# Four exponentials from one difference, turned norms and output products in other places (third layer); sums copied earlier (first layer)

## What was changed

In the third layer VectorE writes one difference, `gap = k - pmax(before)`. ScalarE makes `-argument` of each of the four exponentials as a relu of `gap` with a bias and a sign, then exponentiates. `xnT` of the next group is turned ahead of the down product and copied by ScalarE alone; the output product of the group before stands behind unit 5, and `r` behind it; reciprocals, gating, `add("o")` and the measuring move to later places on VectorE. In the first layer `lc` is copied between the gates, without waiting for `all`, and `shares()` runs ahead of the chunks. New small columns: `fade = exp(time_decay)`, `wdec = -fade`, `minus_first = -time_first`.

```diff
 # layer0, ScalarE
+        def within_sums(g):
+            jobs.wait_filled(act, 0, ("sums", g))
+            nc.scalar.activation(lc[:, :, :].rearrange("p c h -> p (c h)"), jobs.bank(("sums", g))[:, 0:256],
+                                 ACT.Copy).then_inc(lc_ready.sem, 1)
         def block_sums(g):
-            jobs.wait_filled(act, 0, ("all", g))
-            jobs.wait_filled(act, 0, ("sums", g))
             bank = jobs.bank(("sums", g))
-            nc.scalar.activation(lc[:, :, :].rearrange("p c h -> p (c h)"), bank[:, 0:256], ACT.Copy).then_inc(
-                lc_ready.sem, 1)
...
+            jobs.wait_filled(act, 0, ("all", g))
             nc.scalar.activation(total[:, :, :].rearrange("p c h -> p (c h)"), jobs.bank(("all", g))[:, 0:256],
...
-        for u in range(SHARED):
-            gate(0, u)
+        gate(0, 0)
+        gate(0, 1)
+        within_sums(0)
+        gate(0, 2)
+        gate(0, 3)
         for g in range(GROUPS):
             if g > 0:
                 in_proj(g, 0)
                 square(g - 1, NCH - 1)
+                within_sums(g)
             block_sums(g)
 # layer0, VectorE
         dispatch()
+        shares()
         for g in range(GROUPS):
...
-                if (g, c) == (0, 0):
-                    shares()
 # layer2, TensorE
+        turn(0, "xnT", xn)
         for g in range(groups):
-            pe.wait_ge(xn_ready.sem, xn_ready.done(g))
-            turn(g, "xnT", xn)
...
             hidden(g, 2)
-            if g > 0:
-                output(g - 1)
             hidden(g, 3)
             time_mix(g, 0, "k", w.k)
             time_mix(g, 1, "v", w.v)
-            time_mix(g, 2, "r", w.r)
             hidden(g, 4)
             hidden(g, 5)
+            if g > 0:
+                output(g - 1)
+            time_mix(g, 2, "r", w.r)
+            if g + 1 < groups:
+                pe.wait_ge(xn_ready.sem, xn_ready.done(g + 1))
+                turn(g + 1, "xnT", xn)
             down(g)
 # layer2, ScalarE, after k and v
+            silu(g, 4)
+            silu(g, 5)
+            act.wait_ge(gap_ready.sem, gap_ready.done(g))
...
+            for pair in (((c1, 1.0, lambda k: fade[:, k:k + 1]), (c2, -1.0, lambda k: wdec[:, k:k + 1])),
+                         ((e1, 1.0, lambda k: col("time_first", k)), (e2, -1.0, lambda k: minus_first[:, k:k + 1]))):
+                if g > 0 and pair[0][0] is e1:
+                    jobs.wait_filled(act, 0, ("o", g - 1, GT // 2 - 1))
+                for buf, sign, bias in pair:
+                    for k in range(DK):
+                        nc.scalar.activation(buf[:, k, :], gap[:, k, :], ACT.Relu, bias=bias(k), scale=sign)
+                act.drain()
+                for buf, sign, bias in pair:
+                    nc.scalar.activation(buf[:, :, :], buf[:, :, :], ACT.Exp, scale=-1.0).then_inc(exp_ready.sem, 1)
...
-            silu(g, 4)
-            silu(g, 5)
-            for n, buf in enumerate((c1, c2, e2, e1)):
-                act.wait_ge(arg_ready.sem, arg_ready.done(g, n))
-                nc.scalar.activation(buf[:, :, :], buf[:, :, :], ACT.Exp).then_inc(exp_ready.sem, 1)
             if g + 1 < groups:
+                take_xnT(g + 1)
                 norm_again(g + 1)
 # layer2, VectorE: exponents, after the scan of pmax
-            for k in range(DK):
-                nc.vector.scalar_tensor_tensor(out=c1[:, k, :], in0=pmax[:, k, 0:GROUP], scalar=wdec[:, k:k + 1],
-                                               in1=pmax[:, k, 1:], op0=ALU.add, op1=ALU.subtract)
...
-            nc.vector.tensor_tensor(e1[:, :, :], pmax[:, :, 0:GROUP], q[:, :, :], ALU.subtract).then_inc(
-                arg_ready.sem, 1)
+            nc.vector.tensor_tensor(gap[:, :, :], kk[:, :, :], pmax[:, :, 0:GROUP], ALU.subtract).then_inc(
+                gap_ready.sem, 1)
 # layer2, VectorE: order of a group
         for g in range(groups):
-            if g > 0:
-                invert(0)
             hidden(g, 0)
-            if g > 0:
-                invert(1)
             hidden(g, 1)
-            if g > 0:
-                gated(g - 1)
...
+            if g > 0:
+                invert(0)
             hidden(g, 3)
             if g > 0:
-                add("o", g - 1)
-                measure_next(g - 1)
+                invert(1)
+                dve.drain()
+                gated(g - 1)
             exponents(g)
...
             hidden(g, 5)
+            if g > 0:
+                add("o", g - 1)
+                measure_next(g - 1)
             sums(g)
-            if g == 0:
-                statistics(2)
-                statistics(3)
+            if g < 2:
+                statistics(g + 2)
             quotient(g)
             if g + 1 < groups:
-                take_xnT(g + 1)
                 add("down", g)
```

More of the change, by code:

```diff
@@ L1984, in layer2 @@
     x2 = part[:, :, :].rearrange("p a n -> p (a n)").rearrange("p (t d) -> p t d", t=GT)
-    q = step = part
+    gap = step = part
     mixed = sb("mixed", [P, 3, DK, GROUP])
     wdec = sb("wdec", [P, DK])
+    fade = sb("fade", [P, DK])
+    minus_first = sb("minus_first", [P, DK])
     kk = sb("kk", [P, DK, GROUP])
@@ L1995, in layer2 @@
     e2 = sb("e2", [P, DK, GROUP])
-    c1, c2, c2v = mixed[:, 0, :, :], mixed[:, 1, :, :], mixed[:, 2, :, :]
+    c1, c2, c2v = mixed[:, 0, :, :], mixed[:, 1, :, :], kk
     rw = e1
@@ L2003, in layer2 @@
     names = []
+    names += [("xnT", 0, k) for k in range(DK)]
     for g in range(groups):
-        names += [("xnT", g, k) for k in range(DK)]
         names += [(name, g, u) for u in (0, 1) for name in ("g", "u")]
-        names += [("x2T", g, k) for k in range(DK)] + [("g", g, 2), ("u", g, 2)]
+        names += [("x2T", g, k) for k in range(DK)] + [(name, g, u) for u in (2, 3) for name in ("g", "u")]
+        names += [(name, g, n) for name in ("k", "v") for n in range(DK)]
+        names += [(name, g, u) for u in (4, 5) for name in ("g", "u")]
         if g > 0:
             names += [("o", g - 1, t) for t in range(GT // 2)]
-        names += [("g", g, 3), ("u", g, 3)]
-        names += [(name, g, n) for name in ("k", "v", "r") for n in range(DK)]
-        names += [(name, g, u) for u in (4, 5) for name in ("g", "u")]
+        names += [("r", g, n) for n in range(DK)]
+        if g + 1 < groups:
+            names += [("xnT", g + 1, k) for k in range(DK)]
         names += [("down", g, t) for t in range(GT // 2)]
@@ L2023, in layer2 @@
     x2_ready = Event(sem("l2_x2_ready"), 1)
-    xT_dve = Event(sem("l2_xT_dve"), 2)
-    xT_act = Event(sem("l2_xT_act"), 2)
+    xT_dve = Event(sem("l2_xT_dve"), 1)
+    xT_act = Event(sem("l2_xT_act"), 3)
     skip_added = Event(sem("l2_skip_added"), 1)
@@ L2028, in layer2 @@
     kvr_ready = Event(sem("l2_kvr_ready"), 6)
-    arg_ready = Event(sem("l2_arg_ready"), 4)
+    gap_ready = Event(sem("l2_gap_ready"), 1)
     exp_ready = Event(sem("l2_exp_ready"), 4)
@@ L2037, in layer2 @@
     decay_exp = sem("l2_decay_exp")
+    signs_ready = sem("l2_signs_ready")
     block = ctx.enter_context(nc.Block())
@@ L2102, in _ @@
         pe.wait_ge(w.sem, 16 * 8)
+        pe.wait_ge(xn_ready.sem, xn_ready.done(0))
+        turn(0, "xnT", xn)
         for g in range(groups):
-            pe.wait_ge(xn_ready.sem, xn_ready.done(g))
-            turn(g, "xnT", xn)
-            pe.wait_ge(xT_dve.sem, xT_dve.done(g, 0))
-            pe.wait_ge(xT_act.sem, xT_act.done(g, 0))
+            pe.wait_ge(xT_act.sem, xT_act.done(g, 1))
             hidden(g, 0)
@@ L2150, in norm_again, with take_xnT @@
             last.then_inc(x2_ready.sem, 1)
+        def take_xnT(g):
+            for k in range(DK):
+                jobs.wait_filled(act, 0, ("xnT", g, k))
+                nc.scalar.activation(xnT[:, k, :], jobs.bank(("xnT", g, k)), ACT.Copy).then_inc(xT_act.sem, 1)
+                jobs.free(act.drain(), ("xnT", g, k))
         act.wait_ge(mem.col_ready, 16)
-        nc.scalar.activation(wdec[:, :], mem.cols[:, COL_AT["time_decay"]:COL_AT["time_decay"] + DK],
+        nc.scalar.activation(fade[:, :], mem.cols[:, COL_AT["time_decay"]:COL_AT["time_decay"] + DK],
                              ACT.Exp).then_inc(decay_exp, 1)
         norm_again(0)
+        take_xnT(0)
         for g in range(groups):
-            jobs.wait_filled(act, 0, ("xnT", g, 1))
-            nc.scalar.activation(xnT[:, 1, :], jobs.bank(("xnT", g, 1)), ACT.Copy).then_inc(xT_act.sem, 1)
-            jobs.free(act.drain(), ("xnT", g, 1))
             silu(g, 0)
@@ L2167, in _ @@
             silu(g, 3)
-            if g > 0:
-                act.wait_ge(rw_ready.sem, rw_ready.done(g - 1))
             for name, dst in (("k", kk), ("v", vv)):
@@ L2174, in _ @@
                     jobs.free(act.drain(), (name, g, n))
+            silu(g, 4)
+            silu(g, 5)
+            act.wait_ge(gap_ready.sem, gap_ready.done(g))
+            if g == 0:
+                act.wait_ge(signs_ready, 1)
```

(48 more changed lines are left out.)

## The computation

```python
def time_mix(x):                       # x is norm(x) of the layer
    xn = layernorm(x) * ln_scale + ln_bias
    prev = xn of the token before (zeros for the first)
    r = sigmoid((xn * mix_r + prev * (1 - mix_r)) @ Wr)
    k = (xn * mix_k + prev * (1 - mix_k)) @ Wk
    v = (xn * mix_v + prev * (1 - mix_v)) @ Wv
    w = -exp(time_decay)
    def step(carry, kv):               # scan over the tokens, per column
        a, b, p = carry
        kt, vt = kv
        q = maximum(kt + time_first, p)
        e1, e2 = exp(p - q), exp(kt + time_first - q)
        wkv = (e1 * a + e2 * vt) / (e1 * b + e2)
        q2 = maximum(w + p, kt)
        ce1, ce2 = exp(w + p - q2), exp(kt - q2)
        return (ce1 * a + ce2 * vt, ce1 * b + ce2, q2), wkv
    return x + (r * wkv) @ Wo
def ffn(x):
    return (silu(x @ gate) * (x @ up)) @ down
```

## The kernel as it stood

| what | number |
|---|---|
| profiled execution | 1473.28 us, span 1471.5 us |
| PE / DVE / ACT / POOL busy, whole span | 87% / 59% / 39% / 24% |
| third layer, window 940 to 960 us | PE 19.16, DVE 16.84, ACT 13.34 us of 20 |
| third layer, window 960 to 980 us | PE 18.20, DVE 19.05, ACT 4.50 us of 20 |
| one group on PE: two turns / k, v, r / two units / output product | 2 x about 1.1 / 10.46 / 7.17 / 3.71 us |
| scan of 128x512 on DVE / ACT copy of a 128x512 bank | 1.27 / 0.60 us |
| ACT Relu of 128x512 / table load | 0.63 / 1.28 us |

### Profiler output for the unedited kernel

How to read it: one execution, slowest core, us unless ns; L and a number is a source line. 1 busy time by engine, 2 the same in 40 slices (tenths; PEclk the granted TensorE clock), 3 DMA queues, 4 the chain that set the end, 5 groups by cost and what they waited for, 6 DMA issues and landing times. The chain is left out here.

```text
span 1471.5 us, 22960 instructions
## 1 busy us (share of the span) xinstructions
PE 1277.7 (87%) x7975; PEld 864.0 (59%) x7975; DVE 872.3 (59%) x1745; ACT 573.9 (39%) x952; POOL 360.5 (24%) x355
## 2 busy tenths in 40 slices
PE   5768988898989787789999998999976789999988
PEld 3435646664675555556766654454564566778755
DVE  6856456655655675353421438898877776556432
ACT  2744475647646650222222224324421225242322
POOL 3067132212302342610040102012111221112161
PEclk9979999999999988989999999999976799999999
DMA  9034215332421322400000040000010342223431
GB/s 350 15 120 140 60 54 155 116 90 66 140 71 33 119 69 72 127 5 1 0 0 0 0 143 0 0 1 1 1 59 16 137 152 92 93 90 123 143 115 54
DMA packets 75586, 111.17 MB, mean 76 GB/s; under 512 B 19508, under 2 KB 50676, under 8 KB 74839
## 3 DMA queue, kind: packets, MB, share of 16 engines
q1 hardware_dynamic: 68998, 92.09, 19.6%
q0 software_dynamic: 6480, 17.70, 3.9%
HBM read 85.49 MB, written 24.26 MB: 75 GB/s over the span
## 5 line engine op out<-in xcount | busy, mean ns | idle before, releaser
L436 PE MATMUL l_banks<-l_xnT,all_region_a 128*128 128x512 f32 x288 | 137.2, 625 | 10.2 <-ACTq L829 9.4
L1001 POOL TENSOR_TENSOR all_region_b<-all_region_b,l_lc 128x512 f32<-128x512 f32 x64 | 89.5, 1421 | 80.1 <-DMA all_region_b<-l_lc_rows 80.1
L2050 PE MATMUL l_banks<-l_xnT,mid_region_c 128*128 128x512 f32 (+1 forms) x192 | 93.2, 637 | 10.8 <-DVE l_xnT L2266 10.8
L436 PEld LDWEIGHTS l_banks<-l_xnT,all_region_a 128*128 128x128 f32 x288 | 55.2, 198 | 70.8 <-issue 58.7
L2997 POOL DMA_INDIRECT mid_vector_rows<-slots_in,l_token_u x39 | 41.1, 1053 | 160.0 <-PE l_banks L2724 126.6
L818 ACT ACTIVATE all_region_b<-all_region_b 128x512 f32<-128x512 f32 x64 | 69.7, 1089 | 11.7 <-PE l_banks L436 7.6
L1228 DVE SCALAR_TENSOR_TENSOR l_xbc<-l_pre,all_cols,l_xbc 128x512 f32<-128x512 f32 x72 | 61.7, 857 | 19.6 <-ACT l_xbc L751 14.6
L2050 PEld LDWEIGHTS l_banks<-l_xnT,mid_region_c 128*128 128x128 f32 (+1 forms) x192 | 36.6, 196 | 59.5 <-issue 47.7
L2676 PE MATMUL l_banks<-all_region_b,mid_region_c 128*128 128x256 f32 x256 | 58.8, 387 | 6.6 <-issue 6.6
L993 POOL TENSOR_TENSOR l_yr<-l_yr,all_neg_half 128x1 f32<-128x1 f32 x16 | 10.3, 643 | 201.2 <-DVE l_yr L1088 201.2
L1648 PE MATMUL l_banks<-all_region_a,l_hT 128*128 128x256 f32 x256 | 56.3, 381 | 3.4 <-ACT l_hT L1746 3.4
(11 more groups left out here) (499 smaller groups left out, 2897.9 us busy)
## 6 DMA issues: line engine op xcount, KB each, us to landing
all_region_a<-l_gate_up SPq DMA_DIRECT2D x39, 512.0 KB
all_region_b<-l_lc_rows SPq DMA_DIRECT2D x256, 64.0 KB
all_region_a<-w_gate_up SPq DMA_DIRECT2D x39, 256.0 KB
all_xa<-slots_in SPq DMA_DIRECT2D x39, 128.0 KB, 2.2
slots_out<-all_xa SPq DMA_DIRECT2D x39, 128.0 KB
slots_out<-all_region_a SPq DMA_DIRECT2D x39, 128.0 KB
slots_in<-l_xp SPq DMA_DIRECT2D x4, 1024.0 KB, 13.0
all_x<-x SPq DMA_DIRECT2D x4, 512.0 KB, 5.6
```

What stands on the lines that cost most here:

```text
L436: return nc.tensor.matmul(out, lhsT, rhs, start=start, stop=stop, **kw)
L1001: nc.gpsimd.tensor_tensor(bc[:, k, :, :], bc[:, k, :, :], spread(lc[:, c, heads], 1, BLK), ALU.subtract).then_inc(dd_ready.sem, 1)
L2050: return nc.tensor.matmul(out, lhsT, rhs, start=start, stop=stop)
```

## A guess before measuring

TensorE and VectorE were taken to bind in turn in the third layer. Gains of 13 (periods) + 2 (layer's end) - 1 (first xnT) + 2 (first layer) = 16 us, off 1475.15, gave 1459 us, range 1450 to 1467.

## On the chip

New time over old: 0.9847, so faster.

The changed kernel took 1454.64 us (median of 10 runs, 1446.02 to 1459.32) against 1475.81 us for the kernel before (10 runs): ratio 0.9847, 95% interval 0.982 to 0.9873. A second time, on another chip, the ratio was 0.9838 (0.9799 to 0.9878).

The account below looks back on a forecast made before the run.

Parts of the forecast that it names:

- TensorE's waits would go and the periods come down to its own work: Third layer: waits for VectorE's xnT copy (10.8 us) and ahead of down (3.3 us) go; three periods gain 13 us.
- 50.3 us a period: Third layer: each of three periods between down products comes near 50.3 us, from 58.3, 52.8 and 52.8 us.
- TensorE's work of 49.9 us a group: Third layer, per group: units 21.5, k, v and r 10.5, output 3.7, turns 2.2, down 12.0 us; about 49.9 us.
- the copy of the turned norms would leave the path: Third layer: xnT is turned and copied under the down product, so TensorE's 10.8 us wait for VectorE's copy goes.
- VectorE's 5.5 us a group: Third layer: three scalar_tensor_tensor passes and one of 4.9 us leave VectorE, 5.5 us a group.
- something that stands ahead of down: Third layer: output, r and the turn stand between the last unit's product and down, so the 3.3 us wait goes.
- 2 us for the layer's end: Third layer's end: VectorE's sums start about 2 us earlier relative to down, a gain of 2 us.
- 1 us was put for the first turned norms: Third layer: the first xnT, copied by ScalarE alone, costs about 1 us.
- 2 us for the first layer: First layer: lc copy 1.9 us earlier and shares off the chunk's path; much ends in other waits, so 2 us gained.
- The feared way to a slower kernel: Third layer: if exponentials set the period, relus add 2.6 us four times, giving 1485.5 us; chance of slower 0.04.

## Afterwards

### Why the prediction was right, and where its terms were off

The main cause: in the third layer TensorE stood waiting 13 us within the three periods from the first group's down product to the fourth's, and now it doesn't. Before, it waited there 9.6 us for VectorE's copy of the turned norms (10.8 less 1.15 at the first group), 2.5 us ahead of the down products (three of 0.83 or 0.84) and 0.8 us for the gated output; after, it was busy 48.0 of 48.0 us in each group. The three periods fell from 163.8 to 144.2 us, by 19.6 us; the kernel's measured gain is 21.2 us. The second part of the 19.6 us is the clock: behind two of its three waits for the copy TensorE ran its next products more slowly. The first two units of the second, third and fourth group in the timeline before:

```profile
915.97 9.90 PE L2050 MATMUL l_banks<-l_xnT,mid_region_c 128*128 128x512 f32 x16 [5.92 <-DVE l_xnT L2266]
...
970.12 7.13 PE L2050 MATMUL l_banks<-l_xnT,mid_region_c 128*128 128x512 f32 x16 [1.80 <-DVE l_xnT L2266]
...
1022.59 8.83 PE L2050 MATMUL l_banks<-l_xnT,mid_region_c 128*128 128x512 f32 x16 [1.92 <-DVE l_xnT L2266]
```

The sixteen matmuls of the second group in the timeline after:

```profile
909.60 7.13 PE L2061 MATMUL l_banks<-l_xnT,mid_region_c 128*128 128x512 f32 x16
```

9.90 and 8.83 us against 7.13 us are 4.5 us in two groups; the third group, behind a wait of 1.80 us, lost nothing. Of the 2.2 us left, 0.9 us is a turn that now stands ahead of the first down product, so that the third period has none, 1.0 us comes of counting each wait from the shown end of the matmuls before it, which lies past the next start even where nothing waits (below), and 0.3 us in the down products is not explained. The Trainium skill ("TensorE: Matmul & The Clock Gate", What's actually happening) has two levels of this clock, 1.2 and 2.4 GHz, the lower one for an engine that has been idle; the trace agrees around the longest wait, of 5.92 us, where the mean granted clock (the third figure from the end) was 0.83, between the two levels, so that part of the stretch was at 1.2 GHz; it was 1.00 throughout the groups after the change.

```profile
908.90:928.90 20.00, 14.08 (x39) 7.04 (x39) 17.50 (x17) 4.43 (x6) 7.08 (x7) 0.83 0.00 0
```

Point by point:

- That TensorE's waits would go and the periods come down to its own work: right in mechanism. The size was off: 50.3 us a period was forecast, 48.1 us measured on average. The mis-sized term is TensorE's work of 49.9 us a group. It was added up from lengths of stretches, and each stretch's shown end lies past the start of the next, as here after the change:

```profile
931.18 7.17 PE L2061 MATMUL l_banks<-l_xnT,mid_region_c 128*128 128x512 f32 x16
938.29 3.72 PE L2061 MATMUL l_banks<-mid_region_c,l_e 128*128 128x256 f32 x16
...
945.28 1.04 PE L2068 MATMUL l_banks<-all_ident,mid_third_xn 128*128 128x128 f32 x8
946.15 11.89 PE L2061 MATMUL l_banks<-mid_region_c,all_xa 128*128 128x256 f32 x48
```

The sixteen matmuls shown with 7.17 us are followed after 7.11, the turn of 1.04 us after 0.87. Differences of starts give 48.4 us with the turn and 47.5 without. Over three periods the forecast lies 6.7 us too high, more than the 4.4 us by which the time was missed: some 4.5 us from these lengths, 0.9 us from the turn that left the third period, and 1.2 us because 50.3 was put above 49.9 without a reason given. The clock had no term at all, and the work counted too high hid it: 163.8 less three times 49.9 leaves 14.1 us, just what the listed waits of 10.8 and 3.3 us make, while the true waits in the periods were 12.9 us and the slower matmuls took 4.5 us more.

- That the copy of the turned norms would leave the path by being turned and taken under the down product: right, but the turn's place is the small part. With the turn alone put back behind the down product and the copy left to ScalarE, the layer took 213.1 us, 3.5 us more than the 209.6 us that it took on the same chip with the whole of the third layer's change. How much of the rest is the copy's move to ScalarE was not tried by itself.
- That VectorE's 5.5 us a group matter: right. With the four arguments back on VectorE and all else kept, the layer took 220.1 us, 10.5 more than those 209.6 us, half of it at the end.
- Not seen at all: the place of the output product and of the reciprocals. With these put back between the middle units and all else changed, the layer took 224.0 us, 14.4 more than those 209.6 us, and the kernel 1477.0 us where the kernel before took 1483.82 (ratio 0.9945): TensorE waited 4.3, 3.8 and 2.0 us for the gated output in the three groups. The prediction counted this move only as something that stands ahead of down. The three parts add up to 28 us, where the layer gained 25.2 us in the first pair of profiles (before and changed) and 16.4 us in a second pair, from one chip (before with the new first layer, and changed): what one part is worth depends on the others. None of the three was put into the kernel before by itself.
- 2 us for the layer's end: right. From the last down product to the output product behind it TensorE needed 19.1 us before and 17.25 us after, 1.85 us less, in both pairs of profiles; the first pair's rows:

```profile
1079.96 3.75 PE L2050 MATMUL l_banks<-mid_region_c,l_e 128*128 128x256 f32 x8 [7.10 <-DVE l_e L2428]
```

```profile
1059.27 3.75 PE L2061 MATMUL l_banks<-mid_region_c,l_e 128*128 128x256 f32 x8 [5.35 <-DVE l_e L2437]
```

The whole end shrank by 3.5 us (28.6 to 25.1) in the first pair and by 0.3 us (27.0 to 26.7) in the second, since the eight matmuls behind these took 1.99 us in one profile of each pair and 3.78 us in the other. 1 us was put for the first turned norms, now copied by ScalarE alone: 2.9 against 2.2 us from the first turn to the first unit, 0.7 us.

- 2 us for the first layer: none shown. The copy of the sums came 1.96 us earlier (64.36 against 66.32 us), but the first layer's part alone had the ratio 0.9995 (0.997 to 1.002). Beside the third layer's part it may still help: that part alone had 0.9906 (0.9872 to 0.994), the whole change 0.9838 and 0.9847, and this stays open.
- The feared way to a slower kernel, relus between silu and VectorE's sums: VectorE waited for the exponentials in the first group and in no other (waited for, us in total, times, longest us).

```profile
DVE l_kk L2352 <- ACT l_mixed L2205: 4.3, 1, 4.3
```

The relus cost ScalarE 5.3 us a group and added no wait of TensorE in the periods. The Trainium skill ("ScalarE: Activation LUTs", Rules for kernel authors) would have relus on VectorE rather than ScalarE, for VectorE's speed per element in bf16; here, in float32, one takes 0.71 us on ScalarE, no run has one on VectorE, and what counted here is that VectorE is the later engine: with the argument passes back on VectorE the layer took 10.5 us more. The same page's section "Table sets: the hidden batching unit" says that relu is in every set; the trace agrees, for relus ran behind silu without a load, and the 1.28 us load stands between them and the exponentials.

So the time fell inside the range for the reason forecast, the waits; the 2 us wrongly put for the first layer made up for some of the 6.7 us too little for the periods, and that the new place of the output product is part of what makes the change pay was luck.

### What to carry to other kernels

Where two engines are both near full, taking work off one is worth what the other's waits allow, so look at each wait of the bound engine for the chain behind it, and move products whose input comes late (here the gated output) behind products that need nothing. Undo parts one at a time from the finished change, not only from the start: here the costs of undoing three parts add up to more than the whole, so a part's worth holds only beside the others. Take a stretch's length from start to start, not from the shown lengths, and check that the waits listed plus the work make up the period: here work counted too high hid the time that the lower clock took.

### What was not expected

The changed code of the first layer took 580.9 to 590.8 us in six profiles, so one profile says nothing of a few us there. The third layer of the change took 205.4, 208.7 and 209.6 us in three, and its first sixteen matmuls 7.13 us in the first of them and 9.77 us in the last: over the layer's first 10 us the granted clock was 1.00 in the one and 0.66 in the other. And the fourth layer, whose code isn't changed, took 384.6 to 386.3 us in all six profiles with a changed third layer, and 382.0 and 382.1 us in the two with the old one. If this holds beyond these single profiles, some 2.5 to 4 us of the gain are given back there; its cause wasn't found.
